# State scan's last group: 28 of 32 features read out, four added up by a column of ones in their own bank, the turned sums last

## The chip, the cores and the metric

One Trainium2 chip; the same program runs on all 8 of its cores, each on two of the 16 batch elements (data parallel, no exchange between cores in the stages spoken of here). The metric is device time in microseconds of the slowest core. Engines: TensorE (PE, with PEld for its weight loads), VectorE (DVE), ScalarE (ACT), GpSimd (POOL), SyncE (SP, which issues the DMAs).

## What is computed

The reference is an eight-block network: hybrid attention with a state-space scan, windowed attention with a feed-forward part, attention, windowed attention again, rotary attention, a mixture of experts, random-feature attention, a mixture of experts. The change touches the scan of the first block alone:

```python
def step(h, inputs):                       # h: (B, D=128, N=128)
    dt, bt, ct, xt = inputs
    dA = jnp.exp(dt[:, :, None] * A)
    h = dA * h + dt[:, :, None] * bt[:, None, :] * xt[:, :, None]
    y = jnp.sum(h * ct[:, None, :], axis=-1)
    return (h, y)
_, ys = jax.lax.scan(step, h0, seq)        # 256 steps
ssm_out = (ys.transpose(1, 0, 2) + x * Dp) @ Wout
```

So for each feature d and each step t: a recurrence over t for 128 states, a sum over the 128 states weighted by C (the read-out), and the direct term x * Dp.

## The kernel before, in words

`scan_stage` (from L2950 on) works on 8 groups on each core: 4 groups of 32 features times 2 batch elements. A trip t (0 to 3) does two groups; the half `par` (0 or 1) says which. The 128 states lie on the partitions; a group's states are a tile `h[par]` of 128 partitions by 32 features x 256 steps. A group is cut into 8 units of 4 features, so a trip has 16 units n. For each unit: PE spreads the decays into a pair of PSUM banks (L3017), ACT takes their exponential (L3158), PE spreads the inputs into a ring of three banks, numbers 2, 3 and 4 (L3041), ACT copies them out (L3164), POOL multiplies them by B (L3269; each 16th unit is DVE's), and DVE runs the recurrence (L3244, TENSOR_TENSOR_SCAN, 1024 columns).

The read-out of a group: for blocks of four steps, PE multiplies the group's states with `readers`, a tile in which ACT has placed the values of C (`fill`, L3169). This gives the sums in `sum_bank` (bank 5, columns 0 to 255), in an order by blocks of steps; ACT copies them to `sums` (`take_sums`, L3175, L3177 for the last group). PE then does `turn`: one matmul of `diag` (the Dp values) with x (L3089, the direct term, start=True) and eight with columns of the identity (L3092), which put the sums in the order feature by step into `out_bank` (bank 5, columns 256 to 511). ACT copies the 32 rows to H (`put_sums`, L3182). For all groups but the last, this lies beside the scans of the next group.

The last group has nothing behind it. Before the change its features are cut in two: features 0 to 23 are read out as above (`read_last(0, 24)`, L3072) once the scan of unit 13 is done, and features 24 to 31 are summed otherwise: POOL (unit 14, L3277) and DVE (unit 15, L3250) multiply the states by C, and `add_up` (L3099) multiplies each such feature's 256 columns by `one`, a tile of zeros with a column of ones, so that the sum over the partitions lands in the feature's row of `out_bank`. POOL sets the columns of features 24 to 31 in `sums` to zero (L3273), so that the turn adds nothing to them.

The order of everything is written out by hand, each engine's instructions in one list, with waits on semaphores. PE's list after the last trip: `read_last`, `turn`, four `add_up` behind the wait for POOL, two and two behind the waits for the two halves of DVE's product, then eight idle matmuls (L3145), which feed nothing. After it a barrier over all engines and the next stage, `output_stage` (PE at L1020, DVE at L1042), then the gated MLP. ACT's list: `fill`, `put_sums` of the last group but one, `take_sums`, `put_sums`. Every matmul here on fp32 operands leaves two LDWEIGHTS and two MATMUL records in the trace.

Of the kernel before, what the change touches and what calls it, by code (L numbers as in the profile page):

```python
# [11 lines left out]
ALU = mybir.AluOpType  # L12
# [2937 lines left out]
def scan_stage(k, name, xh, w, cst, prepared, loads, project, put_in, out, big):  # L2950
# [12 lines left out]
    x_in = [Landed(k, f"x_in{s}", 1, trips) for s in range(2)]  # L2963
    ready = Count(k, "prepared", 3)
    cleared, ones = Count(k, "sums_cleared", 1), Count(k, "one_column", 2)
    weighted_dve, weighted_pool = Count(k, "weighted_by_dve", 2), Count(k, "weighted_by_pool", 1)
    projected, added = Count(k, "attention_projected", 2), Count(k, "attention_added", 2)
    h = [k.arena.take(GROUP_D * SEQ) for _ in range(2)]
    us = [k.arena.take(4 * SEQ) for _ in range(2)]
# [4 lines left out]
    diagonal = readers.rearrange("p (c r s) -> p c r s", c=8, s=36)[:, :, :, 0:4]  # L2974
    pick = cst["pick"].bitcast(BF16)
    decay_bank, u_ring = [k.psum[:, 0:2, :], k.psum[:, 6:8, :]], [k.psum[:, 2 + n, :] for n in range(3)]
    sum_bank, out_bank = k.psum[:, 5, 0:256], k.psum[:, 5, 256:512]

    def four(ap):
        return ap.rearrange("p (d t) -> p d t", d=4)  # L2980
# [7 lines left out]
    def by_feature(ap):  # L2988
        return ap.rearrange("p (h d q) -> p h d q", h=2, q=4)
# [14 lines left out]
    with nc.Block() as block:  # L3004
        @block.tensor
        def _(pe):
# [56 lines left out]
            def read_last(first_d, end_d):  # L3063
# [10 lines left out]
                                             start=(r == 0), stop=(r == 7), skip_group_check=True)  # L3074
                last.then_inc(read.sem, 1)

            def turn(t, par, dg):
                rows = slice(GROUP_D * dg, GROUP_D * dg + GROUP_D)
                own = sums.rearrange("p (h d q) -> p h d q", h=2, q=4)
                pe.wait_ge(put.sem, put.at(t, par - 2))  # L3080
                pe.wait_ge(x_in[1 - par].sem, x_in[1 - par].at(t if par else t - 1))
                if t == 0:
                    pe.wait_ge(ready.sem, ready.at(3))

                pe.wait_ge(taken.sem, taken.at(t, par - 1))
                if t == trips:
                    pe.wait_ge(cleared.sem, cleared.at(1))
                    pe.wait_ge(ones.sem, ones.at(2))
                pe.matmul(out_bank[rows, :], diag[:, rows], xs[1 - par], start=True, stop=False, skip_group_check=True)  # L3089
                for half in range(2):  # L3090
                    for q in range(4):
                        last = pe.matmul(out_bank[rows, half * 128 + q:half * 128 + 128:4], own[:, half, :, q],  # L3092
                                         k.c["ident"][:, q:128:4], start=False, stop=True, skip_group_check=True)
                if t < trips:
                    last.then_inc(turned.sem, 1)

            def add_up(d):

                return pe.matmul(out_bank[3 * GROUP_D:4 * GROUP_D, :], one[:, 31 - d:63 - d],  # L3099
                                 h[1][:, d * SEQ:d * SEQ + SEQ], start=False, stop=True, skip_group_check=True)  # L3100

            def trip(t, dg, before, first=False, last=False):
# [28 lines left out]
            pe.wait_ge(filled.sem, filled.at(trips, -1))  # L3131
            pe.wait_ge(taken.sem, taken.at(trips, -2))
            pe.wait_ge(put.sem, put.at(trips, -2))
            read_last(0, 24)
            turn(trips, 0, trips - 1)
            pe.wait_ge(weighted_pool.sem, weighted_pool.at(1))
            for d in range(24, 28):
                add_up(d)
            for half in range(2):
                pe.wait_ge(weighted_dve.sem, weighted_dve.at(half + 1))  # L3140
                for d in (28 + 2 * half, 29 + 2 * half):
                    last = add_up(d)
            last.then_inc(turned.sem, 1)
            for _ in range(8):
                pe.matmul(u_ring[0][:, 0:256], k.c["mean"].bitcast(BF16)[:, 0:128], k.c["mean"].bitcast(BF16),  # L3145
                          start=True, stop=True)
# [1 line left out]
        @block.scalar  # L3148
        def _(act):

            for s in (decayed, copied, filled, taken, put):
                s.prime(act)
            k.load_table(act, EXP_LN)

            def decay(t, n):
                act.wait_ge(spread_d.sem, spread_d.at(t, n))
                bank = line(decay_bank[n % 2]).rearrange("p (d t) -> p d t", t=SEQ)[:, :, 1:SEQ]
                act.activation(bank, bank, ACT.Exp).then_inc(decayed.sem, 1)  # L3158

            def copy_inputs(t, n):  # L3160
                act.wait_ge(fed_pool.sem, fed_pool.at(t, pool_place(n) - 2))
                for half in range(2):
                    act.wait_ge(spread_u.sem, spread_u.at(t, 2 * n + half))
                    act.copy(buffer_of(t, n)[:, half * 512:half * 512 + 512], ring(t, n, half)).then_inc(copied.sem, 1)  # L3164

            def fill(t, par):
                act.wait_ge(c_in[1 - par].sem, c_in[1 - par].at(t if par else t - 1))
                act.wait_ge(read.sem, read.at(t, par - 2))
                act.copy(diagonal, Cs[1 - par].rearrange("p (c r q) -> p c r q", r=8, q=4)).then_inc(filled.sem, 1)  # L3169

            def take_sums(t, par):
                act.wait_ge(read.sem, read.at(t, par - 1))
                act.wait_ge(turned.sem, turned.at(t, par - 2))
                if t < trips:
                    act.copy(sums, sum_bank).then_inc(taken.sem, 1)  # L3175
                else:
                    act.copy(by_feature(sums)[:, :, 0:24, :], by_feature(sum_bank)[:, :, 0:24, :]).then_inc(taken.sem, 1)  # L3177

            def put_sums(t, par):
                rows, at = slice(GROUP_D * (t - 1), GROUP_D * t), slice(par * SEQ, par * SEQ + SEQ)  # L3180
                act.wait_ge(turned.sem, turned.at(t, par - 2))
                act.copy(out[rows, at], out_bank[rows, :]).then_inc(put.sem, 1)  # L3182

            def trip(t, first=False, last=False):
                for n in range(16):
                    par, m = n // units, n % units
                    decay(t, n)
                    if not by_dve(n + 2) and (not last or n < 14):
                        copy_inputs(t, n + 2)
                    if m == 0 and not (first and par == 0):  # L3190
                        fill(t, par)
                    if m == 1 and not first:
                        put_sums(t, par)
                    if m == 6 and not (first and par == 0):
                        take_sums(t, par)

            copy_inputs(0, 1)
            for dg in range(trips):
                trip(dg, first=(dg == 0), last=(dg == trips - 1))
            fill(trips, 0)  # L3200
            put_sums(trips, 0)
            take_sums(trips, 0)
            put_sums(trips, 1)

# [49 lines left out]
        def _(pool):  # L3254
# [5 lines left out]
            for t in range(trips):  # L3260
# [9 lines left out]
                                       Bs[par].unsqueeze(1).to_broadcast([128, 4, SEQ]), ALU.mult)\  # L3270
                        .then_inc(fed_pool.sem, 1)
            pool.wait_ge(turned.sem, turned.at(trips - 1, 0))
            pool.memset(by_feature(sums)[:, :, 24:32, :], 0.0).then_inc(cleared.sem, 1)  # L3273
            pool.wait_ge(c_in[1].sem, c_in[1].at(trips - 1))
            pool.wait_ge(scanned.sem, scanned.at(trips - 1, 14))
            states = four(h[1][:, 6 * 1024:7 * 1024])
            pool.tensor_tensor(states, states, Cs[1].unsqueeze(1).to_broadcast([128, 4, SEQ]), ALU.mult)\  # L3277
                .then_inc(weighted_pool.sem, 1)

        @block.sync  # L3280
        def _(sp):
# [362 lines left out]
```

## Time and profile before

| | us |
|---|---|
| three runs | 858.97, 861.0, 861.17; median 861.0 |
| the profiled execution | 857.49 |
| its span on the slowest core (core 5) | 855.7 |
| spans of the eight cores | 849.6 to 855.7 |
| the scan stage on core 5 | about 89 to 246 |

The span runs from the first to the last instruction of a core; the profiled execution's own time is 1.8 us more. The tables below give, for a timeline, the start of a run of like instructions, their busy time in all, the engine, the line of the kernel, the operation, what is written and read, their form, how many they are, and in brackets the idle time before the first with what ended it.

### The profile page before, as it was taken

The numbers are of one execution on the slowest core, as the hardware profiler recorded it, in microseconds if no ns is written. First come the engines' busy times: TensorE is split into PE (matmuls) and PEld (weight loads), VectorE is DVE, ScalarE is ACT, GpSimd is POOL, SyncE is SP. The second block draws the span as 40 slices with busy tenths as digits, with TensorE's granted clock in tenths as the row PEclk, the third lists the DMA queues.
The fourth block names the chain that finished last, engine by engine and source line by source line (L and its number), as shares of the span: only waits on it lengthen the run. The fifth ranks groups of instructions, "written<-read, shape, count | busy, mean of one in ns | idle before, by whom it ended". The sixth has DMA issues, their size and how long they took to land. (4 is left out here: it accounts for less than half of the span.)

```text
span 855.7 us, 15917 instructions; the slowest of 8 cores (849.6 to 855.7 us)
## 1 busy us (share of the span) xinstructions
PE 746.2 (87%) x6229; PEld 523.8 (61%) x6229; DVE 527.9 (62%) x816; ACT 506.9 (59%) x935; POOL 333.3 (39%) x291
## 2 busy tenths in 40 slices
PE   7588788888889799799888899899888998788997
PEld 5354566666567377467645477467645877445876
DVE  2675899999935845774564855764664425553523
ACT  4436789898826765775365765775354831344821
POOL 4250799999911740660561650560561000000000
PEclk9699799999999999999999999999999999999999
DMA  8142811101031200300301300300710300000300
GB/s 260 40 115 52 268 28 47 28 28 29 8 119 48 53 2 16 84 2 1 99 2 29 72 2 7 93 2 1 255 47 2 100 1 1 0 1 2 100 1 13
DMA packets 35515, 43.94 MB, mean 51 GB/s; under 512 B 6640, under 2 KB 30832, under 8 KB 34672
## 3 DMA queue, kind: packets, MB, share of 16 engines
q1 hardware_dynamic: 35440, 42.91, 17.3%
q8 instruction: 50, 0.82, 0.4%
q14 instruction: 25, 0.20, 0.1%
HBM read 28.41 MB, written 5.01 MB: 39 GB/s over the span
## 5 line engine op out<-in xcount | busy, mean ns | idle before, releaser
L3244 DVE TENSOR_TENSOR_SCAN arena<-banks,arena 128x1024 f32<-128x1024 f32 x64 | 141.2, 2268 | 3.6 <-ACT banks L3158 3.3
L3269 POOL TENSOR_TENSOR arena<-arena 128x1024 f32<-128x1024 f32 x60 | 139.6, 2363 | 9.1 <-ACT arena L3164 8.9
L1902 POOL TENSOR_TENSOR arena<-arena 128x512 f32<-128x512 f32 x32 | 51.9, 1621 | 89.5 <-DMA arena<-arena 89.3
L3158 ACT ACTIVATE banks<-banks 128x1020 f32<-128x1020 f32 x64 | 64.8, 1012 | 14.5 <-PE banks L3017 13.7
L131 PE MATMUL banks<-w_constants_norm 128*128 128x256 bf16 x449 | 63.2, 280 | 7.8 <-PEq L2804 5.0
L3164 ACT COPY arena<-banks 128x512 f32<-128x512 f32 x120 | 64.9, 595 | 6.7 <-PE banks L3041 4.6
L1271 ACT ACTIVATE arena<-banks,arena 128x256 f32<-128x256 f32 x128 | 55.8, 474 | 21.7 <-PE banks L1230 21.7
L554 DVE TENSOR_REDUCE arena<-banks 128x4 f32<-128x1024 f32 (+1 forms) x40 | 48.5, 1223 | 21.0 <-PE banks L539 16.2
L1240 PE MATMUL banks<-arena 128*128 128x256 f32 x256 | 59.6, 389 | 0.0
L131 PEld LDWEIGHTS banks<-w_constants_norm 128*128 128x128 bf16 x449 | 44.1, 100 | 24.3 <-issue 11.6
L1230 PE MATMUL banks<-Z,arena 128*128 128x256 f32 x256 | 57.4, 380 | 0.0
L3017 PE MATMUL banks<-arena 128*128 128x255 bf16 x256 | 40.5, 282 | 18.1 <-DVE arena L3244 15.3
L1328 DVE TENSOR_TENSOR arena<-arena 128x256 f32<-128x256 f32 x128 | 43.3, 415 | 18.8 <-DMA arena<-scratch_g 18.8
L1240 PEld LDWEIGHTS banks<-arena 128*128 128x128 f32 x256 | 49.5, 195 | 8.2 <-issue 1.3
L1230 PEld LDWEIGHTS banks<-Z,arena 128*128 128x128 f32 x256 | 48.5, 190 | 6.9 <-issue 0.4
L1913 POOL TENSOR_TENSOR arena<-arena,w_constants 128x512 bf16<-128x512 f32 x32 | 36.6, 1143 | 27.8 <-DVE arena L1823 27.8
L3041 PE MATMUL banks<-arena,w_ssm_scan 96*128 96x256 bf16 x256 | 45.1, 281 | 2.5 <-ACTq L2482 1.6
L821 ACT ACTIVATE arena<-banks 128x1024 f32<-128x1024 f32 (+1 forms) x48 | 39.7, 880 | 8.7 <-PE banks L723 8.6
L3017 PEld LDWEIGHTS banks<-arena 128*128 128x128 bf16 x256 | 20.7, 99 | 35.3 <-DVE arena L3244 31.7
L1830 DVE TENSOR_REDUCE arena<-banks 128x2 f32<-128x256 f32 x64 | 28.4, 485 | 22.5 <-PE banks L1584 22.5
L1809 DVE TENSOR_TENSOR arena<-arena 128x512 f32<-128x512 f32 x32 | 37.1, 1178 | 6.5 <-DMA arena<-arena 6.5
L957 POOL TENSOR_TENSOR arena<-arena,w_constants 128x512 uint32<-128x512 uint32 x26 | 27.9, 1100 | 20.5 <-ACT arena L821 20.5
(353 smaller groups left out, 1602.0 us busy)
## 6 DMA issues: line engine op xcount, KB each, us to landing
arena<-arena SPq DMA_DIRECT2D x48, 128.0 KB, 2.3
arena<-in_l_ffn SPq DMA_DIRECT2D x1, 4197.0 KB, 16.4
arena<-scratch_g SPq DMA_DIRECT2D x16, 256.0 KB, 5.3
w_l_ffn<-in_l_ffn SPq DMA_DIRECT2D x1, 3864.5 KB, 18.6
arena<-in_term_picks SPq DMA_DIRECT2D x2, 1536.0 KB, 11.7
arena<-arena SPq DMA_DIRECT2D x32, 64.0 KB, 2.0
arena<-scratch_q SPq DMA_DIRECT2D x6, 256.0 KB, 3.7
arena<-scratch_k SPq DMA_DIRECT2D x6, 256.0 KB, 3.9
```

The lines of the kernel that those rows point to most:

```text
L131: pe.matmul(k.psum[:, bank, 0:256], means[:, 0:128], means, start=True, stop=True)
L554: return dve.tensor_reduce(to, at, AX_X, ALU.max)
L1230: pe.matmul(hbank[f], w1[:, e, f * 128:(f + 1) * 128], z[:, cols(i, u)], start=True, stop=True)\
L1240: last = pe.matmul(obank[u], w2[:, e, f, :], hid[u, e][:, f, :], start=False, stop=(e == EXPERTS - 1 and f == 3))
L1271: act.activation(hid[u, e][:, f, :], hbank[f], ACT.Relu, bias=b1[:, e, f:f + 1])\
L1902: pool.tensor_tensor(half[b][:, g, :], half[b][:, g, :], sin_w, ALU.mult).then_inc(sides[b].sem, 1)
L3017: last = pe.matmul(decay_bank[n % 2][:, i // 2, i % 2 * SEQ + 1:i % 2 * SEQ + SEQ], prepared.selected[:, (32 * dg + d) * 128:(32 * dg + d) ...
L3041: last = pe.matmul(ring(t, n, half)[:, i * SEQ:i * SEQ + SEQ], pick[0:96, d * 128:d * 128 + 128], US[par][0:96, :], start=True, stop=True)
L3158: act.activation(bank, bank, ACT.Exp).then_inc(decayed.sem, 1)
L3164: act.copy(buffer_of(t, n)[:, half * 512:half * 512 + 512], ring(t, n, half)).then_inc(copied.sem, 1)
L3244: dve.tensor_tensor_scan(own(n), line(decay_bank[n % 2]), own(n), 0.0, ALU.mult, ALU.add)\
L3269: pool.tensor_tensor(four(h[par][:, m * 1024:m * 1024 + 1024]), four(buffer_of(t, n)), Bs[par].unsqueeze(1).to_broadcast([128, 4, SEQ]), A ...
```

## The change

The last group is cut 28 to 4 in place of 24 to 8. The read-out takes features 0 to 27 (units 8 to 14) and waits for the scan of unit 14. POOL's product and its semaphore go; DVE's product stays. The turn of the last group is cut in two functions: `straight_last` (the direct term) goes right behind the read-out, then the four `add_up`, then `turn_last` (the eight matmuls with the identity). All three accumulate in `last_bank`, bank 3, columns 0 to 255, in rows 96 to 127, which the input ring used before. ACT's last `put_sums` reads from there. The wait of `turn` for ACT's copy of the sums stands now only in `turn_last`.

```diff
-    weighted_dve, weighted_pool = Count(k, "weighted_by_dve", 2), Count(k, "weighted_by_pool", 1)
+    weighted_dve = Count(k, "weighted_by_dve", 2)
...
-    sum_bank, out_bank = k.psum[:, 5, 0:256], k.psum[:, 5, 256:512]
+    sum_bank, out_bank, last_bank = k.psum[:, 5, 0:256], k.psum[:, 5, 256:512], k.psum[:, 3, 0:256]
...
+            def turn_last():
+
+                rows = slice(3 * GROUP_D, 4 * GROUP_D)
+                own = sums.rearrange("p (h d q) -> p h d q", h=2, q=4)
+                pe.wait_ge(taken.sem, taken.at(trips, -1))
+                pe.wait_ge(cleared.sem, cleared.at(1))
+                for half in range(2):
+                    for q in range(4):
+                        last = pe.matmul(last_bank[rows, half * 128 + q:half * 128 + 128:4], own[:, half, :, q],
+                                         k.c["ident"][:, q:128:4], start=False, stop=True, skip_group_check=True)
+                last.then_inc(turned.sem, 1)
+
+            def straight_last():
+
+                rows = slice(3 * GROUP_D, 4 * GROUP_D)
+                pe.wait_ge(copied.sem, copied.at(trips - 1, 2 * pool_place(15) + 1))
+                pe.wait_ge(x_in[1].sem, x_in[1].at(trips - 1))
+                pe.wait_ge(ones.sem, ones.at(2))
+                pe.matmul(last_bank[rows, :], diag[:, rows], xs[1], start=True, stop=False, skip_group_check=True)
...
                 pe.wait_ge(taken.sem, taken.at(t, par - 1))
-                if t == trips:
-                    pe.wait_ge(cleared.sem, cleared.at(1))
-                    pe.wait_ge(ones.sem, ones.at(2))
...
-                if t < trips:
-                    last.then_inc(turned.sem, 1)
+                last.then_inc(turned.sem, 1)
...
-                return pe.matmul(out_bank[3 * GROUP_D:4 * GROUP_D, :], one[:, 31 - d:63 - d],
+                return pe.matmul(last_bank[3 * GROUP_D:4 * GROUP_D, :], one[:, 31 - d:63 - d],
...
-            read_last(0, 24)
-            turn(trips, 0, trips - 1)
-            pe.wait_ge(weighted_pool.sem, weighted_pool.at(1))
-            for d in range(24, 28):
-                add_up(d)
+            read_last(0, 28)
+            straight_last()
             for half in range(2):
                 pe.wait_ge(weighted_dve.sem, weighted_dve.at(half + 1))
                 for d in (28 + 2 * half, 29 + 2 * half):
-                    last = add_up(d)
-            last.then_inc(turned.sem, 1)
+                    add_up(d)
+            turn_last()
...
-                    act.copy(by_feature(sums)[:, :, 0:24, :], by_feature(sum_bank)[:, :, 0:24, :]).then_inc(taken.sem, 1)
+                    act.copy(by_feature(sums)[:, :, 0:28, :], by_feature(sum_bank)[:, :, 0:28, :]).then_inc(taken.sem, 1)
...
-                act.copy(out[rows, at], out_bank[rows, :]).then_inc(put.sem, 1)
+                act.copy(out[rows, at], (last_bank if par and t == trips else out_bank)[rows, :]).then_inc(put.sem, 1)
...
-            pool.memset(by_feature(sums)[:, :, 24:32, :], 0.0).then_inc(cleared.sem, 1)
-            pool.wait_ge(c_in[1].sem, c_in[1].at(trips - 1))
-            pool.wait_ge(scanned.sem, scanned.at(trips - 1, 14))
-            states = four(h[1][:, 6 * 1024:7 * 1024])
-            pool.tensor_tensor(states, states, Cs[1].unsqueeze(1).to_broadcast([128, 4, SEQ]), ALU.mult)\
-                .then_inc(weighted_pool.sem, 1)
+            pool.memset(by_feature(sums)[:, :, 28:32, :], 0.0).then_inc(cleared.sem, 1)
```

## Rows read from the trace of the kernel before

**Rows 1.** The page's first part: each engine's busy time and instructions.

```profile
PE 746.2 (87%) x6229; PEld 523.8 (61%) x6229; DVE 527.9 (62%) x816; ACT 506.9 (59%) x935; POOL 333.3 (39%) x291
```

**Rows 2.** Span and mean granted clock of three cores.

```profile
core 1: 854.8 us, clock 0.978
...
core 5: 855.7 us, clock 0.972
...
core 7: 849.6 us, clock 0.982
```

**Rows 3.** Windows of core 5: busy us (count) of PE, PEld, DVE, ACT, POOL; clock.

```profile
89.00:237.30 148.30, 128.05 (x1766) 95.16 (x1768) 145.13 (x72) 128.66 (x204) 141.90 (x62) 0.97 0.17 55
237.30:246.40 9.10, 7.36 (x97) 4.58 (x86) 1.29 (x2) 0.68 (x2) 0.17 (x1) 1.00 0.01 2
```

**Rows 4.** Timeline of core 5, PE from the last read-out to the next stage.

```profile
235.56 2.84 PE L3072 MATMUL banks<-arena 128*32 128x96 f32 x127 [0.66 <-ACT H L3182]
...
239.19 0.27 PE L3072 MATMUL banks<-arena 128*32 128x96 f32 x1 [0.78 <-issue]
...
240.03 0.59 PE L3089 MATMUL banks<-arena 128*32 128x256 f32 x2 [0.57 <-ACT arena L3177]
...
240.46 1.12 PE L3092 MATMUL banks<-w_constants,arena 128*32 128x32 f32 x16
...
241.40 3.63 PE L3099 MATMUL banks<-arena 128*32 128x256 f32 x16
...
244.97 1.05 PE L3145 MATMUL banks<-w_constants_norm 128*128 128x256 bf16 x8
...
246.46 1.10 PE L1020 MATMUL banks<-H,w_l_attn_a 128*128 128x256 f32 x4 [0.45 <-DVEq L59]
```

**Rows 5.** Timeline of core 5, ACT in the same stretch.

```profile
234.35 0.40 ACT L3169 COPY arena<-arena 128x256 f32<-128x256 f32 x1
234.94 0.36 ACT L3182 COPY H<-banks 32x256 f32<-32x256 f32 x1 [0.19 <-PE banks L3092]
239.50 0.32 ACT L3177 COPY arena<-banks 128x192 f32<-128x192 f32 x1 [4.19 <-PE banks L3072]
245.07 0.36 ACT L3182 COPY H<-banks 32x256 f32<-32x256 f32 x1 [5.25 <-PE banks L3099]
```

**Rows 6.** Timeline of core 5, DVE and POOL in the same stretch.

```profile
223.90 13.33 DVE L3244 TENSOR_TENSOR_SCAN arena<-banks,arena 128x1024 f32<-128x1024 f32 x6
237.33 1.29 DVE L3250 TENSOR_TENSOR arena<-arena 128x512 f32<-128x512 f32 x2
...
234.97 0.15 POOL L3273 MEMSET arena<- 128x64 f32 x1
235.08 2.39 POOL L3277 TENSOR_TENSOR arena<-arena 128x1024 f32<-128x1024 f32 x1
```

**Rows 7.** Read-outs of 128 and 96 columns, core 5: a timeline row; min/median/max ns.

```profile
229.41 1.08 PE L3057 MATMUL banks<-arena 128*32 128x128 f32 x32
...
L3057 PE MATMUL banks<-arena x896: 269/273/298, 113.2 to 230.2; 128*32 128x128 f32 x180
...
L3072 PE MATMUL banks<-arena x128: 243/246/270, 235.6 to 239.2; 128*32 128x96 f32 x128
```

**Rows 8.** Windows of L3072 (PE, PEld, clock, DMA share, GB/s); the page's instruction queue.

```profile
236.00:236.50 0.50, 0.50 (x36) 0.50 (x29) 1.00 0.15 33
...
q8 instruction: 50, 0.82, 0.4%
```

**Rows 9.** Timelines: last read-out record of cores 0 and 4; core 7's read-out.

```profile
236.61 0.27 PE L3072 MATMUL banks<-arena 128*32 128x96 f32 x1 [0.52 <-issue]
...
236.59 0.27 PE L3072 MATMUL banks<-arena 128*32 128x96 f32 x1 [0.97 <-issue]
...
232.84 2.85 PE L3072 MATMUL banks<-arena 128*32 128x96 f32 x128 [0.66 <-ACT H L3182]
```

**Rows 10.** Windows of core 3 around a fall of the granted clock.

```profile
226.50:230.00 3.50, 1.93 (x18) 1.22 (x17) 3.50 (x2) 2.65 (x5) 3.50 (x2) 1.00 0.00 0
230.00:233.40 3.40, 2.74 (x65) 2.63 (x66) 3.29 (x3) 0.87 (x3) 3.10 (x3) 0.51 0.02 5
```

## The prediction

> **What bounds the kernel now.** I read the page's busy shares first: PE is busy for 87% of the span and no other engine for more than 62% [rows 1]. That is a mean over stages, so the stage of the change is read by itself. From 89 to 237.3 us DVE is busy for 145.1 of 148.3 us: the scan stage runs at the rate of the recurrences (six of the last in 13.33 us, 2.22 each [rows 6]), and nothing that PE does beside them counts. From the end of the last scan to the next stage, 237.3 to 246.4, it is turned round: PE is busy for 7.36 of 9.1 us, DVE for 1.29, ACT for 0.68, POOL for 0.17 [rows 3]. These 9 us are what the change touches, on each core by itself, so all cores gain or lose alike; the slowest is core 5, with core 1 only 0.9 us behind it and core 7 the fastest [rows 2].
>
> Then the timeline of core 5, PE's lane [rows 4]. The read-out starts at 235.56, released by ACT's `put_sums`, which ends at 234.94 + 0.36 = 235.30 [rows 5]. Of its 128 records 127 run back to back; then nothing for 0.78 us, and the 128th starts at 239.19, with "issue" as what ended the gap: no semaphore, PE had no instruction. ACT takes the sums from 239.50 to 239.82 [rows 5], and the turn's direct term starts at 240.03 after an idle 0.57 put down to that copy. The eight turned matmuls start at 240.46, the eight `add_up` at 241.40, the idle matmuls at 244.97, the next stage at 246.46 [rows 4]. DVE's products are ready at 237.33 + 1.29 = 238.62 and POOL's at 235.08 + 2.39 = 237.47 [rows 6]: neither is late, so `add_up` runs at PE's own rate.
>
> **What each PE step takes, from the differences of those starts** [rows 4]: direct term 240.46 - 240.03 = 0.43; eight turned matmuls 241.40 - 240.46 = 0.94; eight `add_up` 244.97 - 241.40 = 3.57, or 0.446 each. From the start of the last read-out record to the first idle matmul: 244.97 - 239.19 = 5.78 us.
>
> **The change, part by part.**
>
> (a) Four `add_up` go: -4 x 0.446 = -1.79 us, all on the path.
>
> (b) The wait for ACT's copy leaves the path. Before, PE went from 239.19 to 240.03 between the last read-out record and the direct term, 0.84 us. Now the direct term and the four `add_up` that follow don't need the copy; the term's own waits (last input copy, x, the ones) were over long before, POOL's ones above all. They start one record later, some 0.03 us (a record every 0.02 inside the read-out, see (c)), so -0.81. The cover: the copy starts 0.31 after the last record's start, takes 0.32 for 192 columns, so at most 0.38 for 224, and was seen by PE 0.21 after its end: 0.90 after 239.19. `turn_last` can't start before 0.03 + 0.43 + 4 x 0.446 = 2.24 after it. So 1.3 us of cover are left; without them the wait would cost back at most those 0.81.
>
> (c) The read-out gets 112 columns in each matmul in place of 96. Core 5's 127 records with 0.246 each take 2.84 together, one every (2.84 - 0.246) / 126 = 20.6 ns. With 128 columns 32 records take 1.08: (1.08 - 0.273) / 31 = 26.0 ns [rows 4, 7]. Between the two, 112 columns give 23.3 ns, by plain proportion to the 96 columns 24.0. So 127 records take 0.34 to 0.43 us longer. Whether it counts hangs on the gap before the 128th. At that place the instruction queue of the DMA shows a burst: 33 GB/s for half a microsecond from 236.0, which is 16 KB, where its page row has 50 packets of 0.82 / 50 MB = 16 KB in all; PE and PEld have 12,458 records together [rows 1, 8], 249 to a packet. PE runs the read-out's first 254 records in 2.6 us and then, as I read it, is at the end of what it holds. The block's arrival fixes the restart, not the read-out's speed; and PE's list is the same up to there, so the block ends before the same record. The gap is 0.78 on core 5 and from 0.52 to 0.97 on six of the eight cores [rows 4, 9], more than 0.43 on each. There the wider read-out costs nothing. On core 7 (no gap: 128 records in 2.85) it costs up to 0.43 [rows 9], and core 3, the eighth, whose clock fell [rows 10], ran its read-out at half clock. I take nothing for core 5, and keep 0.43 as the other end.
>
> The Trainium skill (Runtime: NRT & Kernel Launch, "Instruction fetch mechanics") says that instructions come in blocks of 256 (16 KiB), fetched while the block before runs, and that the fetch is hidden because the sequencer issues more slowly than the blocks arrive. The size is that of rows 8; the hiding is not what the "issue" gap of rows 4 shows, where instructions of 20 ns outrun it. Were the rule right here, the gap would have another cause, the read-out's 0.43 would count on all cores, and the time would be that of rival 1.
>
> (d) The read-out now waits for the scan of unit 14, not 13. The last of six scans ends at 237.23 [rows 6], so the one before it at 235.0, and POOL, which waited for the same scan, starts its product at 235.08. The read-out's start is set by `put_sums` at 235.30 + 0.26, so 0.3 to 0.5 us of margin is left. Nothing. If the margin were gone, the later start would again be taken out of the gap first.
>
> (e) POOL's product (2.39 us) goes. It was ready 3.9 us before the first `add_up` at 241.40, so nobody waited for it. Nothing; at best DVE's product beside it gets shorter, by less than its own 1.29 and without anyone who waits for that, so nothing from either side. Its memset of half the width ends before 235.12, long before `turn_last`.
>
> (f) The matmuls add into bank 3, not bank 5. What it lets PE do is write while ACT reads bank 5, counted in (b). That bank's last input copy stands in ACT's list before the `fill` at 234.35 [rows 5]. Nothing else is queued on PE behind the new waits but this same chain.
>
> (g) `turn_last` comes at the end: the same eight matmuls, 0.94. ACT's last copy used to start 0.10 after the first idle matmul (245.07 against 244.97). Behind the turn before, it began at 234.94, 0.04 after the end of the turned records; by the same step it comes 0.2 to 0.3 after the first idle matmul's start. It takes 0.36 and PE's idle matmuls last 1.05, so PE still ends the stage; if instead ACT does, this costs 0.1 to 0.2. I take nothing.
>
> (h) Everything later (output stage, its weights' DMAs behind the barrier) starts earlier by the same amount; no transfer is in flight over this stretch that would keep its old time.
>
> The sum on core 5: after, from the 128th record: 0.03 + 0.43 + 1.79 + 0.94 = 3.19 us; before 5.78; gain 2.59, or 1.79 + 0.81 by (a) and (b). On a core without the gap 2.2. Against the profiled execution's own 857.49 (span 855.7 and 1.8 around it): 854.9. The median of the three runs shown is 861.0, 3.5 above this execution, whose traces I don't have; the gain is a fixed piece of PE's chain, so I take it off the median, at 2.5 as the slowest core of an execution is not always one with the full gap: 858.5 us.
>
> **How it could go otherwise.**
>
> 1. The gap moves with the read-out, or is not there in the slowest core: then the wider columns cost 0.43 and ACT's later copy up to 0.2. Gain 2.59 - 0.43 - 0.2 = 1.96, time 859.0. For it: core 7. Against: the burst of rows 8, and the gap on six cores. It is on the same side of the bound.
>
> 2. A larger gain: the fewer records of PE (16 less) shift where later blocks end, and one stall of up to 0.97 [rows 9] goes that I don't count: 857.5. By the same token one could come: 859.5. Both are unlikely: a stall needs a block that is run in less than a fetch takes, and in the rest of the scan 3,534 records take 148.3 us, 10.7 for 256 [rows 3], against 2.6 here.
>
> 3. The other side: the granted clock. On core 3 PE was busy for only 1.93 of 3.5 us from 226.5, and from 230 to 233.4 the clock was 0.51, about 1.2 GHz in place of 2.4 [rows 10]. In the changed kernel PE has 1.8 us less to do ahead of the next stage. Were the clock to fall behind the scan on the slowest core, a stretch of 3.4 us at half clock would do 1.7 us less work; the output stage and the MLP behind it are PE's. It decides from the second such stretch: 2 x 1.7 = 3.4 us lost against 2.6 won, 861.8; with four it is 6.8 - 2.6, 865.2, the first that is slower by over 0.3%. Against: the work taken out is work and idle alike (1.79 busy, 0.81 idle), the idle matmuls stay, and core 5 has 1.00 through this stretch [rows 3].
>
> 4. The change doesn't shorten the path: another engine holds the barrier. Time 861.0. Against: DVE, POOL and ACT are done before PE in rows 4 to 6, and SP has nothing there.
>
> **How the numbers follow.** Chances: forecast 0.60, rival 1 0.20, rival 2 0.10, rival 3 0.05, rival 4 0.05. What a measurement of this kernel can tell from no change is about 0.3%, 2.6 us; the three runs differ among themselves by 2.2. The forecast's gain of 2.5 is 0.29%, just under this, so the measured value falls on either side of the bound almost alike: of the forecast and rivals 1 and 2 (0.90) a little under half comes out faster by over 0.3%. Faster 0.45, within 0.3% 0.51, slower 0.04. The range: the gains of 1.5 to 3.6 of rivals 1 and 2 give 857.4 to 859.5, and the spread of the runs' median adds about 1.4 on either side: 856.0 to 861.0.
>
> **What would show it.** In the trace after: 128 L3072-like records of 112 columns, 23 to 24 ns apart, with a gap before the last shrunk to about 0.35 on core 5's like, and none on a core like 7; the direct term right behind; four `add_up` with no idle; the turned matmuls without a wait for ACT; and 3.2 us from the last read-out record to the idle matmuls. Wrong would be: a wait named DVE or ACT ahead of `add_up` or `turn_last`; the read-out's last record later than 3.8 us after its first; the barrier ended by ACT; a clock of 0.5 behind the scan on most cores.

## The result

| | median | runs |
|---|---|---|
| before, in the comparison | 857.87 us (855.22 to 861.17) | 9, the three shown ahead among them |
| changed | 854.34 us (853.68 to 856.92) | 9 |
| ratio | 0.9957, 95% interval 0.9939 to 0.9974 | |

The changed kernel is faster, by 0.43% or about 3.7 us of 857.87; the interval reaches from 2.2 to 5.2 us. Forecast were 2.5 us and a time of 858.5, range 856.0 to 861.0. The time is outside the range and the direction is right. The level was wrong; the gain of 2.5 lies inside the interval, but below its middle. The six later runs of the kernel before lie between 855.22 and 858.52, so the first three (858.97 to 861.17) were high. The profiled execution of the changed kernel took 853.80.

The timeline of core 5 in the changed kernel, PE and ACT from the read-out to the next stage, answers [rows 4, 5]; line 3095 is the direct term, 3115 `add_up`, 3085 the turned matmuls, 3158 the idle ones, 3190 and 3195 ACT's copies:

```profile
231.52 3.27 PE L3072 MATMUL banks<-arena 128*32 128x112 f32 x127 [0.66 <-ACT H L3195]
234.95 0.28 PE L3072 MATMUL banks<-arena 128*32 128x112 f32 x1 [0.17 <-issue]
235.08 0.59 PE L3095 MATMUL banks<-arena 128*32 128x256 f32 x2
235.27 0.35 ACT L3190 COPY arena<-banks 128x224 f32<-128x224 f32 x1 [4.01 <-PE banks L3072]
235.51 1.89 PE L3115 MATMUL banks<-arena 128*32 128x256 f32 x8
237.23 1.12 PE L3085 MATMUL banks<-w_constants,arena 128*32 128x32 f32 x16
238.29 1.05 PE L3158 MATMUL banks<-w_constants_norm 128*128 128x256 bf16 x8
238.39 0.36 ACT L3195 COPY H<-banks 32x256 f32<-32x256 f32 x1 [2.77 <-PE banks L3085]
...
239.78 0.67 PE L1020 MATMUL banks<-H,w_l_attn_a 128*128 128x256 f32 x2 [0.45 <-DVEq L59]
```

These rows show what the change was to do: behind the read-out no PE row has a wait in brackets until the barrier; the gap ahead of the 128th record has shrunk from 0.78 to 0.17; ACT's copy (235.27 to 235.62) lies beside the direct term and the first `add_up`. I call "tail" the time from the first read-out record to the first matmul of the output stage. On core 5 it went from 246.46 - 235.56 = 10.90 [rows 4] to 239.78 - 231.52 = 8.26 us.

The rest of this text uses three figures for each kernel: the ratio to the kernel before, timed beside it on the same chip; the mean over the eight cores of their spans in all its timed executions, which is steadier than the slowest core's; and the mean tail of the eight cores in its profile.

| kernel | ratio (95% interval) | mean span of a core | mean tail |
|---|---|---|---|
| before, again | 1.0001 (0.9978 to 1.0024) | 854.3 (beside: 853.6) | 10.96 |
| changed, again | 0.9943 (0.9919 to 0.9967) | 850.4 (853.6) | 8.38 |
| split only | 0.9971 (0.9948 to 0.9993) | 851.6 (853.6) | 9.07 |
| order only | 0.9981 (0.996 to 1.0003) | 852.5 (853.6) | 10.16 |
| before, 128 records more | 0.9985 (0.997 to 1.0) | 852.3 (853.5) | 10.25 |
| changed, 16 records back | 0.9968 (0.9955 to 0.9982) | 851.1 (853.5) | 8.34 |
| changed, clock kept | 0.9964 (0.9953 to 0.9976) | 850.0 (853.5) | 7.97 |
| changed, term early | 0.997 (0.9955 to 0.9986) | 851.1 (854.2) | 8.00 |
| changed, two idle matmuls | 0.9965 (0.9948 to 0.9981) | 851.0 (854.2) | 7.62 |
| all together | 0.9957 (0.9941 to 0.9974) | 850.5 (854.2) | 7.62 |
| before, 16 records less | 0.9986 (0.9969 to 1.0002) | 852.6 (853.6) | 10.11 |

In brackets stands the kernel before in the same comparison. A mean span is uncertain by 0.2 to 0.3 us (one standard error). The mean tails of the two first profiles are 10.74 before and 8.73 changed. An execution in which a die's cores ran long at a low clock is left out of all figures.

### The profile page after: what moved, and what is told of

It reads as the page before. It is cut to its first block and busy times, and to the rows that moved or that the text cites. A ratio compares the mean times of both kernels' runs of the same rounds, so it can differ in the third digit from the quotient of the medians.

```text
span 852.0 us, 15899 instructions; the slowest of 8 cores (846.2 to 852.0 us)
## 1 busy us (share of the span) xinstructions
PE 743.4 (87%) x6221; PEld 524.0 (62%) x6221; DVE 528.2 (62%) x816; ACT 506.6 (59%) x935; POOL 330.6 (39%) x290
## 5 line engine op out<-in xcount | busy, mean ns | idle before, releaser
L1902 POOL TENSOR_TENSOR arena<-arena 128x512 f32<-128x512 f32 x32 | 51.3, 1602 | 88.9 <-DMA arena<-arena 88.8
L1809 DVE TENSOR_TENSOR arena<-arena 128x512 f32<-128x512 f32 x32 | 37.3, 1185 | 5.0 <-DMA arena<-arena 2.5
L1823 DVE TENSOR_TENSOR arena<-arena 128x512 f32<-128x512 f32 x32 | 35.1, 1098 | 3.1 <-POOL arena L1908 2.5
```

Source lines behind the costliest of these rows:

```text
L1902: pool.tensor_tensor(half[b][:, g, :], half[b][:, g, :], sin_w, ALU.mult).then_inc(sides[b].sem, 1)
```

## The experiments

### Where the level lies, and the gain again

The two kernels unchanged, in one comparison.

> The kernel before, unchanged, timed against itself, to see where the forecast's level failed. My theory now: the three runs with the median of 861.0 were high, and the level of this kernel is near the profiled execution's 857.5; then this gives 857 to 858.5 and a ratio within 0.15% of 1. Rival: the kernel's level differs between chips or loads by several us; then ratio still 1 but the level lies elsewhere, and a comparison across them has an error of that size.

> The changed kernel again, with more rounds. Theory by my sum: 2.2 to 2.6 us less than before (ratio 0.9970 to 0.9974). Rival: there is a further gain outside the last group's tail, of about 1 us (ratio near 0.9957, 3.7 us). In the trace, from the first read-out record to the first matmul of the output stage: 8.3 us on a core at full clock against 10.9 before; where the granted clock is 0.5 in the read-out, 0.5 to 1.5 us more.

Before against itself gave 1.0001, with an interval of 0.23% to either side. But the median of the kernel before was 858.17 in the 28 executions beside it and 860.02 in its own 10, and in three later comparisons on other chips 858.07, 859.66 and 858.88. So both theories on the level hold in part: the three first runs were high, and the level of one kernel moves by 1 to 2 us from one set of runs to the next, which is almost as much as the gain that was to be forecast. The changed kernel gave 0.9943; its cores took 850.4 us in the mean against 853.6, a gain of 3.2 us, or 3.4 against both sets of before taken together. The tail's share is 10.85 - 8.56 = 2.3 us, by the means of two profiles each. About 1 us is left outside, as the rival had it, with an uncertainty of 0.3 to 0.4 from the mean spans alone.

### The two halves of the change

Split only: the kernel before with `read_last(0, 28)`, four `add_up` and no product of POOL.

```diff
-            read_last(0, 24)
+            read_last(0, 28)
             turn(trips, 0, trips - 1)
-            pe.wait_ge(weighted_pool.sem, weighted_pool.at(1))
-            for d in range(24, 28):
-                add_up(d)
```

> The kernel before with the 28 to 4 split alone (order, bank and the wait for ACT's copy as before). Theory (the wider read-out hides in the gap ahead of its last record): the tail from read-out to output stage goes from 10.9 to 9.1 us, four add_up or 1.79 less, and the time falls by 1.8. Rival (the gap moves with the read-out): 1.79 less 0.43, so a tail of 9.5 and 1.4 us of gain.

Order only: the changed kernel with `read_last(0, 24)`, POOL's product and eight `add_up`, between `straight_last` and `turn_last`.

> The changed kernel with the 24 to 8 split of before (POOL's product back): only the order and the own bank are new. Theory: the wait for ACT's copy goes, 0.81 us, tail of 10.1 with the gap ahead of the last read-out record at 0.8 as before. Rival: an eight-feature add_up behind the wait for POOL's product finds a new wait, or ACT's last copy ends the stage; then under 0.6 us of gain.

Split only has a tail of 9.07 in the mean, 1.8 less than before, and of 9.12 on its core 0, where the gap is 0.27; order only has 10.16, 0.7 less. Core 7 of order only shows the part that went:

```profile
237.06 0.27 PE L3072 MATMUL banks<-arena 128*32 128x96 f32 x1 [0.77 <-issue]
237.19 0.59 PE L3095 MATMUL banks<-arena 128*32 128x256 f32 x2
```

The direct term starts 0.13 after the last record's start, in place of 0.84 [rows 4], and the gap is that of before, 0.77. Together 1.8 + 0.7 = 2.5: the two parts of the sum, 1.79 and 0.81, are both there and add up, within a tenth or so. In the mean the wider read-out took nothing away, as forecast. It does where no gap can take it in: at full clock and without a gap, the last record starts 2.60 us behind the first with 96 columns (core 7 of before) and 3.02 with 112 (core 1 of changed, again), 0.42 more. In mean span split only is 2.0 us below, order only 1.1; the excess over their tails is within what these runs can resolve.

### Is the gap a fetch of instructions?

The kernel before with eight more matmuls of 32 columns in the second trip, 16 more records on PE.

```diff
                     spin(ring(t, n, half)[:, 0:SEQ], idle)
+                    if t == 1 and n < 6:
+                        for _ in range(1):
+                            pe.matmul(ring(t, n, half)[:, 0:32], ...)
```

> The kernel before with eight more idle matmuls of 32 columns (16 records of PE) in the second trip of the scan, nothing else. Theory (the gap ahead of the last read-out record is the wait for PE's next block of instructions): the gap moves forward by 16 records of PE's list, so the read-out splits 119 or 120 to 8 or 9 in place of 127 to 1, and the record before the end has none. Rival (the gap belongs to the last matmul, which carries the semaphore update): it stays 127 to 1.

The timeline of core 1:

```profile
233.95 2.68 PE L3076 MATMUL banks<-arena 128*32 128x96 f32 x119 [0.66 <-ACT H L3186]
237.57 0.43 PE L3076 MATMUL banks<-arena 128*32 128x96 f32 x9 [0.95 <-issue]
```

127 to 1 has become 119 to 9: eight matmuls put in 100 us earlier moved the gap by exactly eight matmuls. Cores 6 and 7 show the same. It does not belong to the last matmul; it belongs to a place in PE's list of instructions. On the other five cores there was no gap at all, which the expectation did not have. One time was taken, 857.59.

With 64 such matmuls in place of eight (two in each half of all 16 units):

> The kernel before with 64 more idle matmuls of 32 columns in the second trip (128 records of PE), spread over units in which PE has slack. Theory: the block now ends in the middle of the read-out, but its successor was asked for some 64 matmuls earlier, ahead of the last turn, and is there in time: no gap, the read-out's 128 records within 2.9 us, tail 10.9 to 10.1, 0.6 to 0.8 us off. Rival (not a fetch): tail unchanged at 10.9. The scan stage itself should not get longer; if it does, it is by under 0.5 us.

No core has a gap: five run the read-out's 128 records in 2.85 us with a tail of 9.86 or 9.87; the other three ran part of it at half clock (tails 10.87 to 10.93). The cores take 1.2 us less in the mean span (852.3 against 853.5); the ratio is 0.9985, with an interval that reaches 1.0. So 128 records more to run did not cost the time that they take, and by the mean span the kernel got faster. The fetch theory had 0.6 to 0.8 for the tail, which fell by 0.6; what else may have gone is the next finding.

The traces of the kernel before also show the fetch itself, and why core 7 has no gap. In the window of core 5 that [rows 8] show, from 236.0 to 236.5, all of the DMA's traffic is one packet of the instruction queue. It starts 0.9 us behind the read-out's first record, and PE goes on at 239.19. On core 7 the like packet starts at 231.05, 1.8 us ahead of the read-out's start at 232.84. Its window from 231.0 to 231.5, and a line of the DMA view of the same stretch:

```profile
231.00:231.50 0.50, 0.50 (x10) 0.44 (x8) 0.50 (x1) 0.50 (x1) 0.50 (x1) 1.00 0.11 33
...
q8 instruction: 1, 0.02, 11.3%
```

Over all 14 profiles of this study, 41 cores have a gap of 0.16 us or more inside the read-out. On each of them the packet starts 0.8 to 1.6 us behind the first record, and PE goes on 2.2 to 2.9 us behind the packet's start. So the gap is the wait for a packet that comes too late. Why it comes earlier on some cores is not shown.

### The microsecond outside the tail

I laid PE's starts behind the tail over one another, before and changed. In the mean of the cores they agree for 100 us into the next stages; at the first matmuls behind the swaps of the second windowed layer the changed kernel is about 2 us ahead. (The block behind the scan's has two windowed layers. The expectations below say "the first windowed layer"; their rows are those of the second, at 338 to 344 us. In the first one, at 270 us, the wait is 1.3 in both kernels.) There DVE (L1809) and POOL (L1902) wait for the DMAs that swap the halves of the heads (L1942). DVE's first L1809 of that layer in the timelines of core 5, before and changed:

```profile
343.58 0.69 DVE L1809 TENSOR_TENSOR arena<-arena 128x512 f32<-128x512 f32 x1 [2.75 <-DMA arena<-arena]
```

```profile
334.23 0.69 DVE L1809 TENSOR_TENSOR arena<-arena 128x512 f32<-128x512 f32 x1 [1.23 <-ACT arena L1717]
```

The DMAs are no longer what it waits for last. The DMA view of core 5 of the kernel before, from the first swap's issue at 338.16 to 342.8, has one packet of PE's instructions in it; the same stretch of the changed kernel, 330.33 to 334.9, has none (it comes at 334.96). The rows of the line in these stretches, issue ns (min/median/max) and time to landing, are for the kernel before:

```profile
L1942 SPq DMA_DIRECT2D arena<-arena x7: 507/575/1559, 338.2 to 342.8; - x7
...
DMA to landing us min/median/max: 1.9/2.0/3.6
```

and for the changed one:

```profile
L1942 SPq DMA_DIRECT2D arena<-arena x8: 507/576/581, 330.3 to 334.6; - x8
```

One issue took 1.56 us in place of 0.58, and the slowest transfer 3.6 in place of 2.0. The changed kernel has 16 records less on PE (two each for four matmuls' loads and multiplications), so each later fetch comes 16 records later in PE's list. The packet has not gone; it now falls beside a later swap. In the changed kernel's core 5 it stretches an issue to 1.23 us, and POOL's second product waits for the DMAs, where it followed the first at once before:

```profile
L1942 SPq DMA_DIRECT2D arena<-arena x5: 575/577/1231, 334.6 to 337.8; - x5
...
337.52 1.27 POOL L1902 TENSOR_TENSOR arena<-arena 128x512 f32<-128x512 f32 x1 [1.47 <-DMA arena<-arena]
```

In the kernel with 128 records more no instruction packet falls within 12 us of the first swap's issue, and on its core 1 no issue of L1942 from 334 to 343 us takes over 0.58. I put the 16 records back, behind the idle matmuls of the scan stage's end.

```diff
+            for _ in range(8):
+                pe.matmul(u_ring[0][:, 0:32], ..., start=True, stop=True)
```

> The changed kernel with 16 records of PE put back behind the eight idle matmuls of its end (eight matmuls of 32 columns, about 0.2 us). In the traces so far the first L1809 of DVE in the first windowed layer waited 2.05 to 3.00 us on all 24 cores of the kernels with as many PE records as before, and 1.22 to 1.27 us on all 24 cores of those with 16 less. Theory: PE's instruction fetch then falls beside the first swap's DMAs (2.7 us behind their first issue in place of 4.5) and holds one of them up. With the records put back the wait is again 2.0 to 3.0 us, and the part behind the scan's tail is 0.4 to 0.8 us longer than in the changed kernel. Rival (it hangs on POOL's missing product, not on PE's records): the wait stays at 1.25 and the rest as it is.

And I took 16 away from the kernel before (eight idle matmuls of the second trip), with the last group's work as it was.

```diff
+                        if t == 1 and n in (0, 1, 6, 8):
+                            idle = 2
```

> The kernel before with eight idle matmuls less in the second trip of the scan (16 records of PE), so that its list is as short as the changed kernel's and nothing of the last group's work is changed. Theory: the change's gain outside its own sum is the place of PE's instruction fetches. Then DVE's first L1809 waits 1.22 to 1.27 us on all cores (2.05 to 3.00 in the kernel before), the gap of the read-out falls behind its last record and partly into the wait for ACT's copy (tail 10.0 to 10.7 in place of 10.9), and the time is 1.0 to 1.6 us below before, ratio 0.998 to 0.999. Rival: the L1809 wait stays above 2 us and the time as before; then the 0.8 us hang on something else of the change.

Core 5's first L1809 of the layer with the records put back, and in the kernel before with 16 less:

```profile
339.51 0.69 DVE L1809 TENSOR_TENSOR arena<-arena 128x512 f32<-128x512 f32 x1 [2.62 <-DMA arena<-arena]
```

```profile
338.40 0.69 DVE L1809 TENSOR_TENSOR arena<-arena 128x512 f32<-128x512 f32 x1 [1.22 <-DMA arena<-arena]
```

The wait follows the number of PE's records and not POOL's product: 2.27 to 2.79 us on the eight cores with them put back, 1.22 to 1.27 on the eight with 16 less, though the latter still have POOL's product. Over all 14 profiles it is 1.22 to 1.27 us on the 72 cores of the nine kernels' profiles in which the fetch falls elsewhere, and 1.57 to 3.00 on the 40 others.

In time: the changed kernel with the records put back is 2.4 us below before in mean span (851.1 against 853.5), where the changed kernel is 3.2 to 3.4; the kernel before with 16 less is 1.0 below (852.6 against 853.6). Of this 1.0 the greater part, 10.85 - 10.11 = 0.7, is the tail: six of its cores have 9.86 to 9.90 us and no gap in the read-out, as that place of the list now lies behind it, in the turn. Most of the 2 us of lead is given back within 10 us, to later waits of that layer. Over the 72 and 40 cores, what is left is 0.6 us (standard error 0.13) at 123 us behind the tail, 0.8 (0.2) at 369, 0.3 (0.25) at the end. So the place of the later fetch is shown in the layer's waits, and how much of it reaches the time is not settled better than 0 to 1 us.

### The clock in the read-out

In the changed kernel's first profile five of eight cores had part of the last turn or read-out at half clock, in its second two; before, one and two. Windows of core 1 of the changed kernel (PE, PEld, DVE, ACT, POOL busy and counts, clock, DMA share, GB/s), which answer [rows 10]:

```profile
227.30:230.80 3.50, 1.93 (x21) 1.23 (x19) 3.50 (x2) 2.62 (x5) 3.50 (x2) 0.99 0.00 0
230.80:234.20 3.40, 2.74 (x58) 2.63 (x60) 3.30 (x3) 0.74 (x3) 0.61 (x2) 0.50 0.02 5
```

It is the picture of core 3 before: PE busy for 1.93 of 3.5 us, and then a clock of 0.50, 1.2 GHz, through the turn and the first part of the read-out. PE's list up to there is the same in both kernels. I filled the idle time: ten idle matmuls behind the decays of unit 14, four behind the turn, fourteen less in the third trip.

```diff
+                    if last and n == 14:
+                        pe.wait_ge(copied.sem, copied.at(t, 2 * pool_place(14) + 1))
+                        spin(ring(t, 14, 1)[:, 0:SEQ], 10)
```

> The changed kernel with 14 idle matmuls moved from the third trip into the last two units of the last trip, where PE idles (ten behind the decays of unit 14, four behind the turn); PE's list keeps its length. In the changed kernel's two traces 7 of 16 cores ran some of the last read-out at a granted clock of 0.5, and their tails are 8.9 to 9.8 us against 7.8 to 8.5. Theory: PE's idle 1.57 and 0.66 us there are what lets the clock fall; with them filled no core or at most one of 8 has 0.5 between 226 and 240 us, and the mean tail goes from 8.6 to 8.2, 0.3 to 0.6 us off the time. Rival: the falls come as often as before (chance of where a stretch begins), or the idle matmuls delay the decays of unit 15 and cost 0.1 to 0.5.

The same windows of the same core:

```profile
227.30:230.80 3.50, 3.02 (x29) 2.19 (x28) 3.50 (x2) 2.65 (x5) 3.50 (x2) 1.00 0.00 0
230.80:234.20 3.40, 3.13 (x99) 2.79 (x100) 3.27 (x3) 0.82 (x3) 0.74 (x2) 1.00 0.02 5
```

No core fell. Together with the last kernel of this text, which has twelve idle matmuls behind those decays and none behind the turn, 0 of 16 cores fell there, against 25 of 96 in the twelve profiles without it. The mean tail is 7.97, against 8.56 of the changed kernel's two profiles. The times don't show it: 850.0 in mean span against 849.9 and 850.4. Expected were 0.3 to 0.6 us, and the tails differ by 0.6, but the difference of two mean spans is uncertain by 0.3 to 0.4: the gain is clear in the trace and not shown in the time.

### Shorter still

The direct term ahead of the read-out, in the idle time before it:

```diff
+            straight_last()
             pe.wait_ge(filled.sem, filled.at(trips, -1))
...
             read_last(0, 28)
-            straight_last()
```

> The changed kernel with the direct term ahead of the read-out, in PE's idle time between the last turn and the read-out (0.66 us), which the own bank makes possible. Theory: the term's 0.43 us leave the path: tail 8.0 to 7.4 us on cores at full clock with no gap (7.8 in the changed kernel), time 0.4 less than the changed kernel's (ratio to before 0.995 to 0.996). Rival: the read-out starts later by as much, because the waits ahead of it are looked at only behind the term; then the tail stays at 7.8 to 8.3.

Two idle matmuls at the end in place of eight:

> The changed kernel with two idle matmuls at the end of the scan stage in place of eight; six matmuls of 32 columns in the second trip keep PE's list as long as before. It tells which engine ends the stage. Theory of the forecast (PE ends it, with its idle matmuls): the eight end 1.05 us after the first one's start, ACT's last copy 0.46 after it, so the next stage starts about 0.5 to 0.6 earlier. Rival (ACT's copy ends the stage): no difference in the tail. A fall of the clock in the output stage would show in its granted clock and cost up to 1.7.

And all three:

> All together on the changed kernel: direct term ahead of the read-out, twelve idle matmuls behind the decays of unit 14 (twelve less in the third trip), two idle matmuls at the end (six narrow ones in the second trip). If the parts add up: 0.4 (direct term) + 0.3 (clock; the tails of the earlier kernel with idle matmuls were 7.97 against 8.56 in the mean) + 0.5 (fewer idle matmuls at the end), a tail of 6.9 to 7.2 us, and 1.0 to 1.3 us below the changed kernel: ratio to before 0.994 to 0.995. Rival: without the idle matmuls at the end the clock falls behind the scan and takes it back.

Tails on cores at full clock and without a gap: 7.81 changed, 7.38 with the term early (core 1), 7.24 with two idle matmuls. Core 4 of the latter:

```profile
234.38 3.27 PE L3075 MATMUL banks<-arena 128*32 128x112 f32 x128 [0.66 <-ACT H L3198]
237.49 0.59 PE L3098 MATMUL banks<-arena 128*32 128x256 f32 x2
237.92 1.89 PE L3118 MATMUL banks<-arena 128*32 128x256 f32 x8
239.65 1.12 PE L3088 MATMUL banks<-w_constants,arena 128*32 128x32 f32 x16
240.70 0.39 PE L3161 MATMUL banks<-w_constants_norm 128*128 128x256 bf16 x2
241.63 1.10 PE L1020 MATMUL banks<-H,w_l_attn_a 128*128 128x256 f32 x4 [0.53 <-DVEq L59]
```

From the first idle matmul to the next stage are 241.63 - 240.70 = 0.93 us, against 1.49 in the changed kernel (238.29 to 239.78): PE's idle matmuls, not ACT's copy, ended the stage, and the tail is 0.57 us shorter. With the term early 0.43 go where there is no gap; five cores have a gap (0.16 to 0.32), which now lies four records before the read-out's end. All together has a gap of 0.26 to 0.88 on all eight cores, ten records before the end: the term and the six narrow matmuls now stand ahead of the read-out (the twelve idle ones are balanced by twelve less in the third trip). Its tail is 7.62, not 6.9 to 7.2: what the parts won, the fetch took back. Why the kernel with two idle matmuls, with the same narrow ones, has no gap on any core is not shown.

None of the three times is below the changed kernel's. The lowest ratio of these, 0.9957 for all together (expected 0.994 to 0.995), is that of the changed kernel's first comparison. So the runs show of no version here that it beats the changed kernel.

## Why the prediction missed, step by step

**The level (wrong, and what put the time outside the range).** The prediction worked its sum out against the profiled execution, 857.49 - 2.59 = 854.9, and then moved it to the median of three runs, 861.0, and took the range's lower end from there. Measured were 854.34. The sum against the execution whose durations it used would have been 0.6 us off. The spread of 1.4 that it allowed for the median of runs was too small by itself: medians of the unchanged kernel lie between 857.87 and 860.02 in the later sets. That the sum on the lower level comes so near is in part luck: its gain was 2.6 where 3.7 was measured, and the level itself moves by more than the 0.6. Two levels 3.5 us apart, both measured, called for a range that held both.

**(a) Four `add_up` less, 1.79.** Right: split only is 1.8 shorter in the tail; in the changed kernel the four take 237.23 - 235.51 = 1.72.

**(b) ACT's copy off the path, 0.81.** Right but for a tenth: order only is 0.7 shorter; the term starts 0.13 after the last record, not 0.03. There is cover, 1.6 us: the copy ends at 235.62 and `turn_last` starts at 237.23.

**(c) The wider read-out costs nothing.** 127 records in 3.27 us are (3.27 - 0.276) / 126 = 23.8 ns each, forecast 23.3 to 24.0. On core 5 the gap went from 0.78 to 0.17 and the last record came 3.43 after the first, before 3.63: PE went on 0.2 earlier; the restart did not move with the read-out. Only where there is no gap does the wider read-out cost its 0.42, the prediction's other end. That the gap is a fetch, which was a reading, is shown by the shifted kernels and by the packet's time on each core. What the Trainium skill says (Runtime: NRT & Kernel Launch, "Instruction fetch mechanics") of blocks of 256 instructions agrees with these traces: 249 records to a packet [rows 8], and a gap that keeps its place in PE's list. That fetching them is mostly hidden does not hold here, where 128 matmuls pass in 2.85 us.

**(d), (e), (f)** Nothing, as forecast: the read-out starts 0.26 after `put_sums` (230.90 + 0.36) as before, and POOL's product was waited for by nobody.

**(g) The turned matmuls last, nothing.** They take 1.06 from their start to the next row's, where 0.94 was forecast; why is not shown. The copy starts 0.10 after the first idle matmul, not 0.2 to 0.3, and PE ends the stage, as the kernel with two idle matmuls shows by its tail, shorter by 0.57.

So the chain from the 128th record takes 238.29 - 234.95 = 3.34 us (forecast 3.19), and the gain of the chain 2.44 (2.59). Without a gap it is 9.87 - 7.81 = 2.06 by the tails (forecast 2.2), and the mean over all cores, with their gaps and clocks, is 2.3.

**(h) Everything later moves by the same amount (wrong).** The gain that is not in the sum is here, about 1 us by the mean spans. "No transfer is in flight" was true of the tail; but 16 records less on PE move each of its later fetches, and one of them had lain beside the first of the swaps' DMAs, some 90 us on. How much of the missing 1 us this explains is open: it takes 0.8 to 1.7 us off a wait there, and what is left of that at the end of the kernel is 0.3 with an error of 0.25. Rival 2 had named something near this, as 0.97 us for one stall with a chance of 0.10, and argued against it that a stall of PE needs a block that is run very fast. The fetch did its harm otherwise: not by making PE wait, but by holding up a DMA that DVE and POOL waited for. For that no dense block is needed, and the argument didn't reach it.

**Rival 3** had the clock fall behind the scan. It fell ahead of it, in the turn and read-out, where PE's idle time was in the kernel before already; the changed kernel's seven such cores have tails of 8.3 to 9.8 us, against 7.81 at full clock without a gap. Rival 1 is right of single cores without a gap, where the gain in the tail is near its 1.96, and wrong of the rest: the gap did not move with the read-out. Rival 4 is refuted by the tails.

The forecast of "just under what can be told from no change" was low, as far as the runs show, by a part that was not in the sum: 2.3 to 2.4 come from the chain, and up to 1 more from elsewhere, of which the later fetch is what the traces show. The two ratios, 0.9957 and 0.9943, allow 2.2 to 5.2 and 2.8 to 7.0 us.

## What to carry to other kernels

Take the gain off the execution whose trace gave the durations, and when its time and the median of the runs disagree by more than the gain, let the range hold both levels. A change that removes or adds instructions on an engine with a long list also moves every later fetch of its instructions: look where those packets fall, both for gaps named "issue" in dense stretches of small matmuls and for a DMA beside them that somebody waits for. To tell such an effect from the change itself, put the same number of idle instructions back.

## What was not expected of the hardware

- A fetch of 16 KB of instructions slowed the DMAs beside it. On core 5 one issue of SP took 1.56 us in place of 0.58, and one transfer landed after 3.6 us in place of 2.0. On the 32 cores of the four kernels with as many PE records as before, DVE's first product started 4.7 to 5.7 us behind the first swap's issue, on the 72 cores of the nine that have the packet elsewhere 3.9.
- Eight idle matmuls more, 100 us earlier, moved a gap of 0.7 to 1.2 us by exactly eight matmuls on three cores. On 41 cores with a gap of 0.16 us or more PE went on 2.2 to 2.9 us behind the start of an instruction packet. Why the packet comes earlier on some cores, so that they have no gap, stays open.
- In kernels whose PE idles ahead of the last read-out (busy for 1.93 of 3.5 us) 25 of 96 cores had half clock there; with that time filled (3.02 of 3.5 on the core shown) none of 16 had.
